# 36 candidate sums per head, another split of the low halves, and attention ahead of the picks' turn

## What was changed

For each head, the sums are now those of the first key of rank 0 with all eight second keys, and of the first keys of rank 1 to 7 with the second keys of rank 0 to 3: 8 + 28 = 36 numbers. The two ranks of a pick are worked out from its place in that list. The low half is left by TensorE and copied by ScalarE in slots 0, 2, 3, 4, 6 and 13, and subtracted by VectorE in the other ten. In slot 5 TensorE does the attention's matmuls ahead of the turning of the picks.

```diff
+    NSUM = K + (K - 1) * K // 2
+    LOW_LEFT = (0, 2, 3, 4, 6, 13)
...
-                    if lagged(stages, k, LOW_LAG) and n % 2 == 0:
+                    if lagged(stages, k, LOW_LAG) and k in LOW_LEFT:
                         low_part(n - LOW_LAG)
...
-                pairs = [P, NT * NHEAD, K, K]
                 side = lambda s: top[:, s].rearrange("p t h k -> p (t h) k")
+                every = sums.rearrange("p t h a -> p (t h) a")
+                pick.add(nc.vector.tensor_tensor(
+                    every[:, :, 0:K], side(0)[:, :, 0:1].to_broadcast([P, NT * NHEAD, K]), side(1), ALU.add))
+                pairs = [P, NT * NHEAD, K - 1, K // 2]
                 pick.link(nc.vector.tensor_tensor(
-                    sums.rearrange("p t h (a b) -> p (t h) a b", a=K), side(0).unsqueeze(3).to_broadcast(pairs),
-                    side(1).unsqueeze(2).to_broadcast(pairs), ALU.add))
+                    every[:, :, K:].rearrange("p g (a b) -> p g a b", b=K // 2),
+                    side(0)[:, :, 1:].unsqueeze(3).to_broadcast(pairs),
+                    side(1)[:, :, 0 : K // 2].unsqueeze(2).to_broadcast(pairs), ALU.add))
...
-                pick.add(ts(rank[:, 0], at, 3, None, ALU.logical_shift_right))
-                pick.add(ts(rank[:, 1], at, K - 1, None, ALU.bitwise_and))
+                row, rows = quarter[:, 0], quarter[:, 1]
+                pick.link(ts(row, at, 2, None, ALU.logical_shift_right))
+                pick.add(ts(rank[:, 0], row, -1.0, 0.0, ALU.add, ALU.max))
+                pick.link(nc.vector.scalar_tensor_tensor(rows, row, 2.0, row, ALU.is_ge, ALU.mult))
+                pick.add(nc.vector.scalar_tensor_tensor(rank[:, 1], rows, -4.0, at, ALU.mult, ALU.add))
...
-                    if lagged(stages, k, LOW_LAG) and k % 2:
+                    if lagged(stages, k, LOW_LAG) and k not in LOW_LEFT:
                         low_part((it - 2) * NPAIR + k - LOW_LAG)
...
-                    if lagged(stages, k, LOW_LAG) and n % 2 == 0:
+                    if lagged(stages, k, LOW_LAG) and k in LOW_LEFT:
                         pe.wait_ge(w_hi_ready, n - LOW_LAG + 1)
...
-                        if k == TURN_AT:
-                            if it == 1:
-                                pe.wait_ge(down_lo_ready, NE * ND // 4)
-                            pe.wait_ge(picks_ready, b + 1)
...
                     if "front" in stages:
                         front(it, k)
                         if it == 0:
                             keys(k)
+                    if "pick" in stages and k == TURN_AT:
+                        if it == 1:
+                            pe.wait_ge(down_lo_ready, NE * ND // 4)
+                        turn_picks(it - 1)
```

More of the change, by code:

```diff
@@ L76, in cross_attention_and_expert_ffn @@
     EXPONENT = 0x7F800000
-    C_SEARCH, C_PICK, C_HOT, C_FINAL = 64, 53, 16, 2
+    C_SEARCH, C_PICK, C_HOT, C_FINAL = 64, 56, 16, 2
     es = ExitStack()
@@ L144, in cross_attention_and_expert_ffn @@
         work = hot_a[:, 0].rearrange("p c t -> p (c t)")
-        sums = work.bitcast(F32).rearrange("p (t h a) -> p t h a", t=NT, h=NHEAD)
+        sums = work.bitcast(F32)[:, 0 : NT * NHEAD * NSUM].rearrange("p (t h a) -> p t h a", t=NT, h=NHEAD)
         weight = work[:, 256:512].bitcast(F32)
@@ L153, in cross_attention_and_expert_ffn @@
         rank = numbers[:, 128:384].rearrange("p (s n) -> p s n", s=2)
+        quarter = hit[:, 0].bitcast(U16).rearrange("p (s n) -> p s n", s=2)
         key2_low, key2_high = rank[:, 0], rank[:, 1]
@@ L259, in cross_attention_and_expert_ffn @@
         low_made = sem("low_made")
-        w_lo_even = sem("w_lo_even")
-        w_lo_odd = sem("w_lo_odd")
+        w_lo_left = sem("w_lo_left")
+        w_lo_taken = sem("w_lo_taken")
         up_done = sem("up_done")
@@ L318, in lagged, with low_left, lows @@
             return "dense" in stages if k >= lag else "tail" in stages
+        def low_left(n):
+            return (n + LOW_LAG) % NPAIR in LOW_LEFT
+        def lows(n, left):
+            whole, rest = (n + LOW_LAG + 1) // NPAIR, (n + LOW_LAG + 1) % NPAIR
+            made = whole * len(LOW_LEFT) + sum(1 for k in LOW_LEFT if k < rest) - sum(1 for k in LOW_LEFT if k < LOW_LAG)
+            return made if left else n + 1 - made
         def flat(t):
@@ L445, in low_part @@
             def low_part(n):
-                act.wait_ge(low_made, n // 2 + 1)
+                act.wait_ge(low_made, lows(n, True))
                 after(act, up_done, n + 1 - WBUF)
                 nc.scalar.activation(w_lo[:, n % WBUF].rearrange("p e t -> p (e t)"), h_ps[n % HBUF][:],
-                                     ACT.Copy).then_inc(w_lo_even, 1)
+                                     ACT.Copy).then_inc(w_lo_left, 1)
             def body(it, stages):
@@ L841, in low_part @@
                                         w_hi[:, n % WBUF].rearrange("p e t -> p (e t)"),
-                                        ALU.subtract).then_inc(w_lo_odd, 1)
+                                        ALU.subtract).then_inc(w_lo_taken, 1)
             def body(it, stages):
@@ L1033, in low_part_done, with turn_picks @@
             def low_part_done(n):
-                pe.wait_ge(w_lo_odd if n % 2 else w_lo_even, n // 2 + 1)
+                pe.wait_ge(w_lo_left if low_left(n) else w_lo_taken, lows(n, low_left(n)))
+            def turn_picks(b):
+                pe.wait_ge(picks_ready, b + 1)
+                after(pe, s_stored, b * NG)
+                turned = s_ps[0][:].bitcast(F16)
+                for q in range(4):
+                    t = turn(turned[:, q * P : (q + 1) * P], picks[:, q].rearrange("p t k -> p (t k)"), ident16[:])
+                t.then_inc(picks_turned, 1)
             def product_with_up(it, k):
@@ L1108, in body @@
                             keys(k)
+                    if "pick" in stages and k == TURN_AT:
+                        if it == 1:
+                            pe.wait_ge(down_lo_ready, NE * ND // 4)
+                        turn_picks(it - 1)
+                    if "front" in stages:
                         if it == 1:
```

## The computation

```python
s1, i1 = jax.lax.top_k(sim1, K)          # K = 8, sorted, largest first
s2, i2 = jax.lax.top_k(sim2, K)
all_sc = (s1[..., :, None] + s2[..., None, :]).reshape(b, t, H, K * K)
fs, pk = jax.lax.top_k(all_sc, K)
fi = jnp.take_along_axis(all_idx, pk, axis=-1)
wd = expert_down[fi]
wu = expert_up[fi]
hidden = jax.nn.gelu(jnp.einsum('btd,bthkd->bthk', xn, wd), approximate=False)
hidden = hidden * jax.nn.relu(fs)
return jnp.einsum('bthk,bthkd->btd', hidden, wu)
```

## Where the time went without the edit

| what | before |
|---|---|
| median of 3 runs | 1152.45 us |
| the profiled execution, its time | 1160.08 us |
| its span | 1158.3 us |
| TensorE (PE) busy | 1116.5 us, 96% |
| VectorE (DVE) busy | 1036.9 us, 90% |
| ScalarE (ACT) busy | 736.2 us, 64% |
| start of L1148 in two following passes | 527.04 us and 592.49 us, so 65.45 us for a pass |
| busy in 542 to 609 us (67 us): PE, DVE, ACT | 66.91, 64.07, 44.53 us |
| granted TensorE clock there, in parts of full speed | 1.00 |

### Its profile

The page is one execution under the profiler, slowest core; times in us unless marked ns, Lnnn a source line. Parts: engine busy times, 40 slices in busy tenths (PEclk is TensorE's granted clock), DMA queues, the critical chain, the costliest instruction groups (busy, mean ns, idle before and its releaser), DMA issues.

```text
span 1158.3 us, 38461 instructions
## 1 busy us (share of the span) xinstructions
PE 1116.5 (96%) x15946; PEld 915.5 (79%) x15946; DVE 1036.9 (90%) x3977; ACT 736.2 (64%) x1273; POOL 22.2 (2%) x25
## 2 busy tenths in 40 slices
PE   6788899999999999999999999999999999998998
PEld 4665678878788888878788887878888887876887
DVE  3787999999999999999999999999999999998833
ACT  2277666666666676666676676576666666664654
POOL 7000000000000000000000000000000000000000
PEclk9599899999999999999999999999999999998999
DMA  9300000000000010101000000000000000000000
GB/s 332 126 2 20 11 11 3 29 3 29 3 20 12 3 29 3 29 3 29 3 20 12 2 29 3 29 2 23 9 20 12 2 20 3 10 3 10 3 11 10
DMA packets 18462, 26.96 MB, mean 23 GB/s; under 512 B 1008, under 2 KB 17264, under 8 KB 17264
## 3 DMA queue, kind: packets, MB, share of 16 engines
q1 hardware_dynamic: 18288, 24.51, 6.5%
HBM read 20.32 MB, written 4.19 MB: 21 GB/s over the span
## 4 chain that ended last, share of the span: by engine, by line
PE 84%; DVE 10%; ACT 2%; issue 2%; POOL 1%; DMA 1%; SPq 0%; DVEq 0%; ACTq 0%; POOLq 0%
PE bank L1068 27%; PE bank L1049 18%; PE bank L1051 9%; PE bank L1102 9%; PE bank L1193 7%; PE bank L1074 2%; PE bank L1177 2%; PE bank L1148 2%; PE bank L1165 2%; PE bank L1129 2%; DVE top_at L717 2%; PE bank L1155 2%; DVE hot_a L811 1%; PE bank L1021 1%; PE bank L989 1%
## 5 line engine op out<-in xcount | busy, mean ns | idle before, releaser
L1068 PE MATMUL bank<-z,down_t 128*128 128x256 f16 x3072 | 380.9, 274 | 1.4 <-DVE w_lo L840 0.9
L1049 PE MATMUL bank<-up,w_hi 128*128 128x256 f16 x2048 | 350.3, 273 | 6.5 <-DVEq L862 5.4
L1068 PEld LDWEIGHTS bank<-z,down_t 128*128 128x128 f16 x3072 | 296.5, 98 | 53.6 <-ACT w_lo L449 3.9
L458 ACT ACTIVATE bank<-bank,gelu_scale 128x512 f32<-128x512 f32 x256 | 169.5, 662 | 197.6 <-PE bank L1068 189.9
L1051 PE MATMUL bank<-up,w_lo 128*128 128x256 f16 x1024 | 279.7, 273 | 0.0
L1049 PEld LDWEIGHTS bank<-up,w_hi 128*128 128x128 f16 x2048 | 199.2, 98 | 48.8 <-issue 12.1
L495 ACT ACTIVATE s_all<-bank,s_scale 128x512 f32<-128x512 f32 x256 | 161.8, 684 | 84.8 <-PE bank L1102 84.8
L832 DVE TENSOR_TENSOR bank<-bank,s_all 128x512 f32<-128x512 f32 x256 | 177.7, 694 | 13.1 <-ACT bank L458 6.9
L442 ACT ACTIVATE w_hi<-bank 128x512 f16<-128x512 f32 x256 | 153.2, 598 | 50.2 <-DVE bank L832 50.0
L811 DVE TENSOR_TENSOR hot_a<-codes_t,col 128x2048 f16<-128x2048 f16 x128 | 155.5, 1214 | 3.0 <-PE bank L1102 2.5
L1102 PEld LDWEIGHTS bank<-hot_b,hot_a 64*128 64x128 f16 x8192 | 111.0, 93 | 32.8 <-issue 28.1
(11 more groups left out here) (134 smaller groups left out, 1098.8 us busy)
## 6 DMA issues: line engine op xcount, KB each, us to landing
x_in<-in_x SPq DMA_DIRECT2D x16, 256.0 KB, 2.8
q_t<-in_ctx SPq DMA_DIRECT2D x16, 256.0 KB, 3.0
s_all<-in_L_ffn_expert_down SPq DMA_DIRECT2D x4, 1024.0 KB, 10.7
s_all<-in_L_ffn_expert_up SPq DMA_DIRECT2D x4, 1024.0 KB, 13.8
out_dram<-x SPq DMA_DIRECT2D x16, 256.0 KB, 2.2
up<-in_L_ffn_w_q SPq DMA_DIRECT2D x1, 2048.0 KB, 12.6
up<-in_L_ffn_keys SPq DMA_DIRECT2D x2, 256.0 KB, 13.6
up<-in_L_xattn_w_q SPq DMA_DIRECT2D x1, 256.0 KB, 2.7
```

What stands on the lines that cost most here:

```text
L458: nc.scalar.activation(tile, tile, ACT.Gelu, scale=gelu_scale[:, 0:1]).then_inc(gelu_ready, 1)
L1049: mm(acc[t], w_hi[:, (n - UP_LAG) % WBUF, e, cols], up[:, 2 * j + e, part, :], start=(j == 0 and e == 0 and t == 0 and part == 0), stop=Fa ...
L1068: h = mm(h_ps[n % HBUF][:, e * NTOK : (e + 1) * NTOK], down_t[:, gp, a, j * P : (j + 1) * P], z16[:, (it + 1) % 3, zp, a, :], start=(e == ...
```

## Expected

TensorE and VectorE together were taken to bound the 65.45 us pass; TensorE's gain was mostly lost to VectorE's +0.4 to +0.5 us, leaving -1 to -2 us from undercounted slack and last passes: 1151 us, 8 in 10 between 1145.5 and 1157.

## Measured

Run time went up by 0.75%.

| kernel | median us | ratio to before | 95% interval |
|---|---|---|---|
| before | 1152.64 | | |
| changed | 1161.30 | 1.0075 | 1.0051 to 1.0100 |

The change made the kernel slower by 0.75%, 8.7 us. It was forecast as most likely a little faster, 1151 us in a range up to 1157 us.

The account below looks back on a forecast made before the run.

Parts of the forecast that it names:

- What TensorE drops: TensorE's steady pass: two of eight subtractions go, 0.43 us, so alone it would need 65.0 us, about 7 us less over 16 passes.
- What VectorE gets: VectorE's steady pass: subtractions +1.2, searches -0.95, addition -0.4, ranks about +0.6; net +0.4 to +0.5 us.
- The price of 1.07 ns for a number: VectorE's searches: rate read from the 1.216 us addition, so 28 numbers fewer save about 0.03 us each.
- just what VectorE has to spare: VectorE's steady pass: the net +0.4 to +0.5 us equals its counted slack of 0.3 to 0.5 us.
- The other side: Slot 2: VectorE, 0.5 us longer, bounds and TensorE waits; 0.3 us more a pass, near 1157 us; slower by over 0.2%: 0.23.
- The order of attention: Slot 5, TensorE: attention's matmuls ahead of the picks' turn cost nothing by themselves.

## Afterwards

### Why the prediction was wrong

The kernel took 8.7 us more (1152.64 to 1161.30 us), where -1 to -2 us was forecast. The main cause is where the subtractions were put. Low halves in slots 8, 10, 12 and 14 went to VectorE, and one in slot 13 was taken from it. That made the stretch in which VectorE works with hardly a gap, from slot 5 to the searches of slot 15, longer by three times 0.6 us: 48.2 us against 46.4. The next stretch can't start before a path through ScalarE's copies, TensorE's attention and ScalarE's softmax has come round, and that path starts at the end of the stretch. It takes 18.4 us, which makes a loop of 66.6 us; with the old stretch the loop would need an estimated 64.8 us, less than the 65.46 us that the pass took for TensorE's sake. With the same number of subtractions for each engine, but the two extra ones of VectorE in slots 2 and 4, the kernel took 1149.2 us; that shows that their place is the cause. With slots 0 to 6 as changed and only the stretch shortened again, by slots 8, 10, 12 and 14 left to TensorE (and 13 given to VectorE), it took 1153.1 us; that shows that the larger part hangs on the stretch.

- **What TensorE drops.** Forecast: two subtractions of 0.21 us in a pass, 65.0 us if it were alone. It had two subtractions fewer, but it was not the bound: it waited 0.79 us for VectorE's low half and 0.46 us for ScalarE's in each pass. The term holds, and nothing of it arrived.
- **What VectorE gets.** Forecast: +1.2 us for the subtractions (two more in a pass), -0.95 for 28 numbers fewer in 32 searches, -0.4 for the addition, +0.6 for the ranks, in all +0.4 to +0.5 us. The trace has +1.2, -1.0 (a MAX8 fell from 212 to 181 ns), -0.4 and +0.65 (0.98 us for the ranks against 0.33). As a sum it was right to 0.1 us. The price of 1.07 ns for a number did not come out of the row it was read from: 1216 ns for 1024 numbers are 1.19 ns each, and the rest must be a fixed part that was not named. The 28 numbers fewer took 31 ns off a MAX8, 1.1 ns each, so this cost nothing. The Trainium skill, "VectorE: DVE Perf Modes", section "The TRN2 errata", gives (N + 151) / 0.96 ns for an fp32 addition of N numbers; if a MAX8 goes by the same slope, 28 numbers are an estimated 29 ns. The trace agrees, with 31 ns.
- **The step that failed** is the next one: this net of 0.45 us was set against VectorE's slack in the whole pass ("just what VectorE has to spare"), as if work and slack could be anywhere in it. The saved 1.4 us lie in slots 0 and 1, where VectorE ran ahead into a wait in slot 5; the added work lies in slots 8 to 14, where it had none. The wait was not used up: it grew from 0.31 to 0.98 us, and that and the 0.45 us of work are the 1.1 us by which the pass grew. Putting the 64 sums and the old ranks back, 0.7 us of work in slots 0 and 1, brought the wait down to 0.3 us, changed the pass by 0.05 us and the time by 1 us (1162.25 us).
- **The sum is a floor, not a time.** With the extra subtractions in slots 2 and 4 VectorE waited for no other engine and the pass was 65.58 us, next to the 65.5 us that the sum gives (65.46 us, 0.45 us more work, some 0.4 us less slack). So this kernel's pass is no shorter than before, as the forecast had it; that it took 5.0 us less than the kernel before beside it (1149.2 against 1154.1 us) comes from ahead of and behind the steady passes, and the forecast had 1 to 2 us.
- **The other side was named, with too small a size and the wrong place.** The prediction had VectorE as the bound with its waits left in place and TensorE waiting at slot 2, where it gave TensorE 1 us of margin, 0.3 us a pass, near 1157 us. In the steady passes TensorE did not wait at slot 2. It waited 0.79 us at slot 0, for the low half that VectorE makes in slot 15 near the end of its stretch. And VectorE's wait in slot 5 was not left in place but grew: work saved ahead of it does not shorten the path through ScalarE that ends it. The low half left in slot 3 lies in that path, ahead of the softmax, in a row of copies and two table loads of 1.28 us each that has no gap. With slot 3 given to VectorE that wait was gone, but the time stayed at 1160.65 us, as VectorE's own work, now eleven subtractions, was nearly as long.
- **ScalarE's share.** With slots 0 to 6 as changed and 8, 10, 12 and 14 left to TensorE again, the kernel took 1153.1 us and a pass 65.92 us; with the old split of eight slots each, and the 36 sums, it was 65.40 us. So the first half of the new split costs 0.5 us of a pass (0.21 for one more subtraction, some 0.25 for TensorE's wait for ScalarE), and the second half the other 0.64 us.
- **The order of attention** was forecast to cost or bring nothing. With the old order put back alone the kernel was slower by some 2.6 us more (11.3 in place of 8.7 us); in the profiled executions 3 us of the difference came ahead of the steady passes, where TensorE's wait for the first picks went from 0.6 to 2.7 us. This and a shorter end (170.5 against 173.2 us) bring the 13.3 us lost in twelve passes to an estimated 8 us, near the measured 8.7; what is left is not told apart, since the profile of before began at a lower clock.

The Trainium skill, "Perfetto Trace Analysis", section "Identifying the Most-Contended Engine", takes the share of occupied time on the Vector engine as a fair measure of how close it is to its limit, and says to optimise the most contended engine first. This case agrees that VectorE was near its limit (96% of a pass before), but the share fell to 95% as it became the bound, and rose to 96% (63.04 of 65.58 us) when the same work was placed elsewhere.

### What to carry to other kernels

When two engines are both full in a software pipeline, a sum of work over a pass says only what the pass can't go below. Before work is moved, mark for each engine the stretch without waits and the place where it waits. Work added to the first can close a loop through the other engines that no sum shows, and work saved ahead of the second may, as here, only lengthen the wait. Then try the same counts in other slots, as here 12 us hung on which slots took them.

### What the runs showed of the hardware

MAX8 and FIND_INDEX8 on 36 numbers in place of 64 took 181 and 193 ns in place of 212 and 225. That is 1.1 ns for each of the 28 numbers fewer. If the price is the same below 36, which no run here shows, an estimated 140 to 150 ns of either do not depend on the number.
